# A twelve-layer network on one core: shorter inverse roots, the time mix as a pipeline over token groups, and another order of gating in the mixture ahead of it

## What was changed

There are three parts. First, every inverse root takes 8 small VectorE operations where it took 11, and where two roots were multiplied, one root of var * (1 + EPS) + EPS * EPS stands in for the pair.

```diff
 def rsqrt(dve, st, v, y, t):
-    st.done(dve.tensor_scalar(t.bitcast(I32), v.bitcast(I32), 1, None, ALU.logical_shift_right))
-    st.done(dve.tensor_scalar(y.bitcast(I32), t.bitcast(I32), -1.0, float(0x5F3759DF), ALU.mult, ALU.add))
-    for _ in range(3):
-        st.done(dve.scalar_tensor_tensor(t, y, -0.5, y, ALU.mult, ALU.mult))
-        st.done(dve.tensor_tensor(t, t, v, ALU.mult))
-        st.done(dve.scalar_tensor_tensor(y, t, 1.5, y, ALU.add, ALU.mult))
+    st.done(dve.tensor_scalar(y.bitcast(I32), v.bitcast(I32), -0.5, float(0x5F1FFFF9), ALU.mult, ALU.add))
+    st.done(dve.scalar_tensor_tensor(t, y, -FIRST_ROOT, y, ALU.mult, ALU.mult))
+    st.done(dve.tensor_tensor(t, t, v, ALU.mult))
+    st.done(dve.scalar_tensor_tensor(y, t, FIRST_ROOT * 2.38924456, y, ALU.add, ALU.mult))
+    st.done(dve.scalar_tensor_tensor(t, y, 0.375 ** 0.5, y, ALU.mult, ALU.mult))
+    st.done(dve.tensor_tensor(t, t, v, ALU.mult))
+    st.done(dve.scalar_tensor_tensor(t, t, -1.25 / 0.375 ** 0.5, t, ALU.add, ALU.mult))
+    st.done(dve.scalar_tensor_tensor(y, t, 1.875, y, ALU.add, ALU.mult))
...
 def front_stats(dve, st, k, g0, g1, inner=False):
...
-        st.done(dve.tensor_tensor(w, rstd, rstd, ALU.mult))
-        st.done(dve.tensor_tensor(w, w, var, ALU.mult))
-        st.done(dve.tensor_scalar(v, w, EPS, None, ALU.add))
-        rsqrt(dve, st, v, r2, t)
-        st.done(dve.tensor_tensor(both, rstd, r2, ALU.mult))
+        t, v, rstd = (sm[:, i:i + 5:4, lo:hi] for i in range(1, 4))
+        dve.tensor_scalar(v[:, 0], t[:, 0], EPS, None, ALU.add)
+        st.done(dve.tensor_scalar(v[:, 1], t[:, 0], 1.0 + EPS, EPS * EPS, ALU.mult, ALU.add))
+        rsqrt(dve, st, v, rstd, t)
```

```diff
-        self.batches = [(0, 1), (1, NG)] if lead or self.solo else [(early, NG)]
+        self.batches = [(0, 1), (1, 2), (2, NG)] if lead else [(0, 1), (1, NG)] if self.solo else [(early, NG)]
...
-    LEAD_TURN, LEAD_GLOWS = 11, {1: (1, 0), 2: (1, 1), 3: (1, 2)}
-    LEAD_LOGITS, LEAD_RATIOS = ((1, 3),), ((0, 0), (1, 5))
+    LEAD_TURN, LEAD_GLOWS = 10, {1: (0, 12), 2: (1, 1), 3: (1, 2)}
+    LEAD_LOGITS, LEAD_RATIOS = ((0, 14), (1, 4)), ((0, 0), (1, 1), (1, 11))
...
-        return 4 * self.nf - 1 + (0 if self.lead and g == 1 else 0)
+        return 4 * self.nf - 1 + (6 if self.lead and g == 1 else 0)
...
-            if s.lead and g == 1 and e == 0:
-                moe_top(dve, st, k, s, 1, NG, 1)
-            if len(s.batches) > 1 and g == 1 and e == 0:
-                moe_gates(dve, st, k, s, 1, NG, 1)
+            if s.lead and g == 1 and e in (0, 2):
+                moe_top(dve, st, k, s, *s.batches[1 + e // 2], 1 + e // 2)
+            if len(s.batches) > 1 and 0 < g < len(s.batches) and e == 0:
+                moe_gates(dve, st, k, s, *s.batches[g], g)
...
-                late = 0 if s.lead and g == 1 else 0
+                late = 4 if s.lead and g == 1 else 0
```

```diff
+    project(0, 0)
+    project(0, 1)
+    front_turn(pe, k, s.norm, NG - 1)
+    project(0, 2)
+    pe.wait_ge(s.norm.ready.sem, s.norm.ready.at(NG))
+    output(0, 0)
+    project(0, 3)
+    output(0, 1)
+    output(0, 2)
+    front_turn(pe, k, lower, 0, 0)
+    front_turn(pe, k, lower, 1, 1)
+    output(0, 3)
+    project(1, 0)
+    project(1, 1)
+    for g in (2, 3):
+        pe.wait_ge(s.o_used, g + 1)
+        front_turn(pe, k, lower, g, 4 + g)
+    project(1, 2)
+    output(1, 0)
+    output(1, 1)
+    project(1, 3)
+    output(1, 2)
+    output(1, 3)
...
+    def states(i, g):
+
+        n, cols = i * NG + g, slice(g * GW, (g + 1) * GW)
+        dve.wait_ge(s.k_out, n + 1)
+        dve.scalar_tensor_tensor(s.kk[:, cols], s.kk[:, cols], 1.0 - s.DECAY, k.ps[:, 3 * (g % 2) + 1, :],
+                                 ALU.mult, ALU.mult).then_inc(s.kv, 1)
+        dve.wait_ge(s.kv, n + 1)
+        begin = 0.0 if g % (NG // B) == 0 else s.states[:, g * GW - 1:g * GW]
+        st.done(dve.tensor_tensor_scan(s.states[:, cols], s.decay[:, :], s.kk[:, cols], begin, ALU.mult, ALU.add))
...
+    states(0, 0)
+    states(0, 1)
+    add(0, 0)
+    states(0, 2)
+    add(0, 1)
+    scales(0)
+    states(0, 3)
+    add(0, 2)
+    add(0, 3)
+    scales(1)
+    st.done(dve.tensor_tensor(k.x[:, :, :], k.x[:, :, :], s.h[:, :, :], ALU.add))
+    states(1, 0)
+    states(1, 1)
+    add(1, 0)
+    states(1, 2)
+    add(1, 1)
+    front_stats(dve, st, k, 0, 1)
+    front_rows(dve, k, s.nxt.norm, 0)
+    states(1, 3)
+    add(1, 2)
+    add(1, 3)
```

More of the change, by code:

```diff
@@ L23 @@
 EPS = 1e-5
+FIRST_ROOT = 0.703952253
 class Steps:
@@ L142, in row_stats @@
         st.done(last)
-    mean, rstd, d, v, t, v2, r2 = (sm[:, k, 0:n] for k in range(7))
+    mean, rstd, d, v, t, v2 = (sm[:, k, 0:n] for k in range(6))
     me, mo = stat[:, 0:n, 1], stat[:, 0:n, 4]
@@ L152, in row_stats @@
     st.done(dve.tensor_tensor(v, v, d, ALU.add))
-    st.done(dve.tensor_scalar(v2, v, EPS, None, ALU.add))
+    if inner:
+        st.done(dve.tensor_scalar(v2, v, 1.0 + EPS, EPS * EPS, ALU.mult, ALU.add))
+    else:
+        st.done(dve.tensor_scalar(v2, v, EPS, None, ALU.add))
     rsqrt(dve, st, v2, rstd, t)
[L155 to L160, removed]
     return mean, rstd
@@ L232, in front_stats @@
     st.done(ins)
[L233 to L236, removed]
-        st.done(dve.tensor_tensor(w, rstd, rstd, ALU.mult))
-        st.done(dve.tensor_tensor(w, w, var, ALU.mult))
-        st.done(dve.tensor_scalar(v, w, EPS, None, ALU.add))
-        rsqrt(dve, st, v, r2, t)
-        st.done(dve.tensor_tensor(both, rstd, r2, ALU.mult))
+    if not inner:
+        var, v, rstd, t = (sm[:, i, lo:hi] for i in range(1, 5))
+        st.done(dve.tensor_scalar(v, var, EPS, None, ALU.add))
+        rsqrt(dve, st, v, rstd, t)
+    else:
+        t, v, rstd = (sm[:, i:i + 5:4, lo:hi] for i in range(1, 4))
+        dve.tensor_scalar(v[:, 0], t[:, 0], EPS, None, ALU.add)
+        st.done(dve.tensor_scalar(v[:, 1], t[:, 0], 1.0 + EPS, EPS * EPS, ALU.mult, ALU.add))
+        rsqrt(dve, st, v, rstd, t)
 def front_rows(dve, k, norm, g, inner=False, plain=None):
@@ L295, in __init__ @@
         self.sparse = Sparse(k, w) if sparse else None
+        self.mixed = None
     TURN, OWN_TURN, OWN_GLOW, OWN_RATIOS = 2, 2, 6, ((0, 4), (1, 2))
-    LEAD_TURN, LEAD_GLOWS = 11, {1: (1, 0), 2: (1, 1), 3: (1, 2)}
-    LEAD_LOGITS, LEAD_RATIOS = ((1, 3),), ((0, 0), (1, 5))
+    LEAD_TURN, LEAD_GLOWS = 10, {1: (0, 12), 2: (1, 1), 3: (1, 2)}
+    LEAD_LOGITS, LEAD_RATIOS = ((0, 14), (1, 4)), ((0, 0), (1, 1), (1, 11))
     def finished(self):
@@ L436, in moe_tensor @@
     if not s.early and not s.lead:
-        keep_busy(pe, k, s.idle_bank, 40)
+        if s.mixed is None:
+            keep_busy(pe, k, s.idle_bank, 40)
         front_turn(pe, k, s.norm, 0)
@@ L447, in moe_tensor @@
         pe.wait_ge(s.hidden.sem, s.hidden.at(n + 1))
+        if n == 0 and s.mixed is not None:
+            pe.wait_ge(s.mixed, 2 * NG)
         if f == 0 and s.y_used.at(g * NE + e - 3) > 0:
@@ L534, in moe_vector @@
     elif s.solo:
-        front_stats(dve, st, k, 0, 1)
-        front_rows(dve, k, s.norm, 0)
+        if s.mixed is None:
+            front_stats(dve, st, k, 0, 1)
+            front_rows(dve, k, s.norm, 0)
         front_stats(dve, st, k, 1, NG)
@@ L560, in moe_vector @@
                     sparse_join(dve, st, k, s.prior, late)
-            if s.lead and g == 0 and e == 4:
-                front_stats(dve, st, k, 1, NG)
-                for late in range(1, NG):
+            if s.lead and g == 0 and e in (4, 5):
+                if e == 4:
+                    front_stats(dve, st, k, 1, NG)
+                for late in ((1,), (2, 3))[e - 4]:
                     front_rows(dve, k, s.norm, late)
-            if s.lead and g == 1 and e == 0:
-                moe_top(dve, st, k, s, 1, NG, 1)
-            if len(s.batches) > 1 and g == 1 and e == 0:
-                moe_gates(dve, st, k, s, 1, NG, 1)
+            if s.lead and g == 1 and e in (0, 2):
+                moe_top(dve, st, k, s, *s.batches[1 + e // 2], 1 + e // 2)
+            if len(s.batches) > 1 and 0 < g < len(s.batches) and e == 0:
+                moe_gates(dve, st, k, s, *s.batches[g], g)
             if w.b2 is not None:
@@ L1305, in __init__, with o_bank @@
         self.o_used = k.sem(f"{n}_o_used")
+        self.scaled = k.sem(f"{n}_scaled")
+        self.nxt = None
         _, self.h, self.kk, self.r, self.states, self.prod, self.decay = carve(
-            k.arena, (k.moe_floats,), (NT, D), (NT * P,), (NT * P,), (NT * P,), (NT * P,), (T,))
+            k.arena, (k.moe_floats,), (NT, D), (NT * P,), (NT * P,), (NT * P,), (NT * P,), (GW,))
         self.norm.plain = self.h
+    def o_bank(self, i, g):
+        return 6 + g % 2 if i == 0 or g < 2 else 2 + 3 * (g % 2)
@@ L1311, in mix_tensor @@
 def mix_tensor(pe, k, s):
-    w = s.w
+    w, lower = s.w, s.norms[1]
     pe.wait_ge(w.loaded, w.loads)
-    for i in range(s.LAYERS):
-        if i:
[L1316 to L1341, removed]
@@ L1361, in mix_vector, with project @@
```

(91 more changed lines are left out.)

## The program it belongs to

```python
x = x + 0.5 * moe(layernorm(x))                 # the third layer's first mixture: 8 experts, top 2
x = x + time_mix(layernorm(x))                  # adds what follows, of the normed x
x = x + 0.5 * moe(layernorm(x))                 # the third layer's second mixture

def moe(x):                                     # hidden width 256
    gates = top2(softmax(gelu(x @ wg1 + bg1) @ wg2))
    return sum(gates[e] * (gelu(x @ w_in[e]) @ w_out[e]) for e in range(8))

def time_mix(h):
    for i in range(2):
        n = layer_norm(h, w[i], b[i])
        kv, r = (n @ Wk[i].T) * (n @ Wv[i].T), sigmoid(n @ Wr[i].T)
        state[t] = 0.95 * state[t - 1] + 0.05 * kv[t]       # along the tokens, one sequence at a time
        h = h + (r * state) @ Wo[i].T
    return h
```

## The kernel as it stood

| what | value |
|---|---|
| time, median of 3 | 2228.19 us |
| time of the profiled execution | 2229.01 us |
| its span in the trace | 2227.3 us |
| TensorE busy | 2027.1 us (91%) |
| VectorE busy | 1492.5 us (67%) |
| ScalarE busy | 1004.6 us (45%) |
| chain that ended last, by engine | PE 80%, DVE 7%, ACT 4%, issue 3% |
| mean granted clock of the core | 0.96 |

### Its profile

The page is one execution under the profiler, slowest core; times in us unless marked ns, Lnnn a source line. Parts: engine busy times, 40 slices in busy tenths (PEclk is TensorE's granted clock), DMA queues, the critical chain, the costliest instruction groups (busy, mean ns, idle before and its releaser), DMA issues.

```text
span 2227.3 us, 39021 instructions
## 1 busy us (share of the span) xinstructions
PE 2027.1 (91%) x13210; PEld 1262.2 (57%) x13224; DVE 1492.5 (67%) x4290; ACT 1004.6 (45%) x1879; POOL 263.7 (12%) x408
## 2 busy tenths in 40 slices
PE   7999999997958889999999998778897899998898
PEld 3523333334748656666666665567574577774576
DVE  6679999976536566676676665445656655777786
ACT  4257767774314345555555553234332333432133
POOL 2262111110053200000000000333000000000000
PEclk9989999998988999999999999879998999999999
DMA  6210000000035400000000000246100000000000
GB/s 227 50 45 24 27 26 23 27 12 22 25 84 166 138 1 1 1 0 0 0 0 0 0 1 15 82 119 206 51 1 0 1 1 1 1 1 1 1 1 20
DMA packets 62913, 78.10 MB, mean 35 GB/s; under 512 B 18954, under 2 KB 36637, under 8 KB 62016
## 3 DMA queue, kind: packets, MB, share of 16 engines
q1 hardware_dynamic: 57536, 67.18, 9.8%
q0 software_dynamic: 4672, 8.99, 1.6%
q10 hardware_dynamic: 576, 0.26, 0.1%
HBM read 64.14 MB, written 10.88 MB: 34 GB/s over the span
## 4 chain that ended last, share of the span: by engine, by line
PE 80%; DVE 7%; ACT 4%; issue 3%; another core or an unknown queue 3%; DMA 1%; SPq 1%; ACTq 0%; POOL 0%; DVEq 0%; POOLq 0%
PE ps L451 12%; PE ps L433 12%; PE ps L1027 6%; PE ps L1061 6%; PE ps L2556 6%; PE ps L2519 5%; PE ps L2540 5%; PE ps L1044 4%; PE ps L829 3%; PE ps L840 2%; PE ps L1011 2%; PE ps L1993 2%; PE ps L1073 2%; ACT arena L1164 1%
## 5 line engine op out<-in xcount | busy, mean ns | idle before, releaser
L451 PEld LDWEIGHTS ps<-l_w,arena 128*128 128x128 f32 x2560 | 342.7, 196 | 220.3 <-issue 153.3
L451 PE MATMUL ps<-l_w,arena 128*128 128x128 f32 x2560 | 347.7, 280 | 56.8 <-ACT arena L502 48.0
L2806 DVE TENSOR_REDUCE arena<-ps 128x1 f32<-128x512 f32 x512 | 326.0, 685 | 39.9 <-PE ps L2519 39.9
L433 PE MATMUL ps<-xnT,l_w 128*128 128x512 f32 x640 | 339.8, 615 | 3.0 <-ACT xnT L265 3.0
L582 DVE SCALAR_TENSOR_TENSOR x<-ps,comb,x 128x128 f32<-128x128 f32 x576 | 162.2, 344 | 207.5 <-PE ps L451 140.5
L2711 ACT ACTIVATE arena<-ps 128x1024 f32<-128x1024 f32 x256 | 252.7, 1023 | 102.0 <-PE ps L2540 101.4
L1227 DVE TENSOR_REDUCE arena<-ps 128x1 f32<-128x128 f32 (+7 forms) x256 | 178.7, 750 | 159.1 <-PE ps L1033 159.1
L502 ACT ACTIVATE arena<-ps,l_b 128x512 f32<-128x512 f32 x192 | 131.5, 687 | 283.0 <-PE ps L433 216.8
L1164 ACT ACTIVATE arena<-ps,arena 128x128 f32<-128x128 f32 (+7 forms) x256 | 187.2, 746 | 13.2 <-DVE arena L1227 13.2
L1172 ACT ACTIVATE arena<-ps 128x512 f32<-128x512 f32 (+1 forms) x192 | 85.5, 489 | 231.4 <-PE ps L1044 231.3
L2519 PE MATMUL ps<-arena 72*128 72x512 bf16 x512 | 184.4, 389 | 1.6 <-DVE arena L2806 1.1
(11 more groups left out here) (446 smaller groups left out, 2724.1 us busy)
## 6 DMA issues: line engine op xcount, KB each, us to landing
arena<-in_l_w SPq DMA_DIRECT2D x124, 256.0 KB
l_w<-in_l_w SPq DMA_DIRECT2D x2, 2048.0 KB, 14.2
l_w<-in_l_w SPq DMA_DIRECT2D x4, 1024.0 KB, 12.5
arena<-s_parts_q SPq DMA_DIRECT2D x28, 144.0 KB
arena<-s_parts_k SPq DMA_DIRECT2D x28, 144.0 KB
arena<-l_y_rows SPq DMA_DIRECT2D x12, 256.0 KB
s_parts_q<-arena SPq DMA_DIRECT2D x6, 256.0 KB, 3.1
s_parts_k<-arena SPq DMA_DIRECT2D x2, 768.0 KB, 4.6
```

Of the source, the lines that this page charges most:

```text
L433: pe.matmul(k.ps[:, n % 2, :], w.w1[:, e, f * P:(f + 1) * P], k.xnT[:, g * GW:(g + 1) * GW], start=True, stop=True).then_inc(s.hidden_mm.s ...
L451: ins = pe.matmul(k.ps[:, 2 + e % 4, j * P:(j + 1) * P], w.h[:, n % 2, j * P:(j + 1) * P], w.w2[:, e, f, :], start=(f == 0 and j == 0), st ...
L2806: dve.tensor_reduce(s.nm2[:, place, qt, half:half + 1], k.ps[:, bank, :], AX.X, ALU.max, negate=True)\
```

## On the chip

The changed kernel took 2189.38 us (median of 9 runs, 2182.91 to 2194.08) where the kernel before, measured beside it, took 2227.36 us (median of 10 runs, 2216.61 to 2233.71).

A forecast was written before the change was run, and what follows sets the result against it. TensorE sets the kernel's end, but VectorE leads where the change acts; savings of 8.5, 13 and 4 us sum to 25.5 us, giving 2203 us, between 2193 and 2215 us in 8 of 10 cases.

The forecast's parts named there:

- the lead mixture: Moving the next step's first-group norm four experts later saves about 11 us, less 2.5 us for table changes: net 8.5 us.
- the time mix: Up to the next mixture's first group, 73 us pass; VectorE should lead with some 51 us of work: net 13 us.
- the inverse roots everywhere else: Each call loses three operations, 0.6 us; six or seven of some thirty calls on the path: 4 us.
- the allowance for stalls and clock: In the time mix, 3 to 5 us of stalls at the layer boundary and as much again for a slower clock.
- The feared half clock of the pipeline: In the time mix, TensorE's 32 us of matmuls become 64; could end near 2233 us; slower by over 0.2%: 0.03.
- the wait and its slow clock: In the lead mixture, TensorE's 8.2 us wait for rows plus some 3 us of slower clock vanish: about 11 us.
- another exchange of tables: In the lead mixture, a third round of gates makes ScalarE change between Exp and Gelu once more: some 2.5 us lost.

The follow-up runs named there:

- the pipeline: Only the new pipelined time mix, with old long roots and old gating, against the kernel before: 2213.05 us, ratio 0.9944.
- the gating part: Kernel before with only the lead mixture's gates in two pieces and the next step's group 0 norm four experts later: 2220.40 us, ratio 0.9983.
- the later norm alone: Kernel before with only the next step's group 0 norm moved four experts later in the lead mixture, gates unsplit: 2222.53 us, ratio 0.9983.

## Afterwards

### Why the prediction was right in direction and too small

The kernel became 38 us faster, with 25.5 us forecast as the sum of three terms: 8.5 us for the lead mixture, 13 us for the time mix and 4 us for the inverse roots everywhere else. Each part of the change was measured alone against the kernel before: the short roots 20.3 us (interval 14 to 26), the pipeline 12.5 us, the gating part 3.8 us. They add to 36.6 us; within these intervals no interplay of the parts shows.

**The main cause of the 38 us is the shorter inverse roots, 20.3 us of it, and the step that failed is their price.** The prediction gave a root on the path outside the two rebuilt stages "three operations, 0.6 us a call", on six or seven calls, 4 us, and counted the roots inside the two stages by their operations in the other terms. In the two profiles the stretch ahead of the lead mixture alone became 14.2 us shorter (11.9 us by the means of five kernels with the old roots and two with the new ones), and nothing but the roots had changed in it. The rest of the error lies in the time mix, told below; the lead mixture came out 1.2 us above its term.

The count was a small part of the miss. Followed piece by piece, the path of the kernel before holds nine root evaluations outside the lead mixture and the time mix, not six or seven: 5.4 us instead of 4 us. Inside the two stages it holds six, of which four make two double roots. All fifteen are worth 13.4 us by their lost operations: nine singles at 0.6 us, two doubles that lose 17 operations at 0.2 us each, two more singles.

The price was the larger part. TensorE waits for a root on the path, and after such a wait the granted clock was seen to fall to its lower level (1.2 GHz of 2.4) for a stretch. The trace shows it at the time mix's last group: before, after 3.37 us of waiting, 12 projection records took 8.12 us; with the roots alone shortened the wait was gone and they took 5.39 us. That the wait was the cause there was shown by filling it with 14 idle matmuls while the roots stayed long: 5.39 us again. Over the whole kernel the time at half clock was 179.8 us before and 154.4 us with the short roots alone. Taking half of TensorE's busy time inside those stretches as what they cost, that is 59.5 us against 50.7 us. Among the five profiles with the old roots this cost runs from 54.6 to 62.8 us, and in the changed kernel it is 48.4 us, so the sign is clear and the 8.8 us are good to some 4 us.

Lost operations and regained clock make 13.4 + 8.8 = 22.2 us, beside 20 to 23 us measured. That this fits so closely is in part luck: the two profiles from which the terms are taken lie 26.1 us apart, not 20 to 23 us. Of these 26.1 us, 9.8 us are less busy time of TensorE and 16.3 us less idling; 14 records are missing from the first profile, which can shift 3 us from one to the other.

The Trainium skill, in "TensorE: Matmul & The Clock Gate", under "Terms", takes the penalty as about the time in the slow state times one half at half rate. The 25.4 us less at half clock would be 12.7 us by that, an estimate. The busy-weighted 8.8 us is nearer to TensorE's 9.8 us less of busy time for the same instructions; the trace bears the rule out in kind and is lower, as TensorE was busy for only 119 of the 179.8 us at half clock before.

A fixed price per call on the old path also misses that roots come onto the path and leave it. By the new form each of the two double roots is one evaluation, which would make thirteen; with the short roots alone the path holds eleven, with the whole change twelve. When each root of the changed kernel was padded by 12 operations the path held twenty, and the kernel lost 62.5 us where twelve roots explain 29 us.

**The time mix: led by VectorE as forecast, with a term 4 to 6 us too small.** The prediction put VectorE's work, short roots included, at 51 us with 3 to 5 us of stalls and as much again for a slower clock, and 13 us saved of the 73 us up to the next mixture's first turn. Measured: 49.6 us busy in a window of 58.2 us, 5.8 us of waiting for outputs, and 17.2 us saved (73.1 to 55.9 us); the allowance for stalls and clock was too wide. The sum also took the next mixture's start as unchanged, but from VectorE's first work for its later groups to its first addition there it is 16.1 us now and was 19.4 us. From the lead mixture's last addition to the solo mixture's last, the kernel gained 19.3 us (323.4 to 304.1), while the short roots alone gained 9.6 us there and the pipeline alone, with long roots, 10.4 us. So the 12.5 us that the pipeline alone gave in the whole kernel's time don't confirm the 13 us, which had the short roots in them.

**The feared half clock of the pipeline did not decide.** The rival was that TensorE, two thirds busy and without its 76 idle matmuls, would drop to half clock and the kernel end near 2233 us. It did drop: a mean clock of 0.85 through the stage, 17.1 us at half clock from there to the end of the solo mixture (20.5 us before, with the idle matmuls). But VectorE led the stage and waited for TensorE's outputs 5.8 us in all, which bounds what the slower matmuls cost it directly. They were not free: ahead of the longest of these waits, 3.4 us, 6 projection records took 4.30 us instead of 2.74 us. And the idle matmuls had themselves kept TensorE busy for some 17 us of the old stage.

**The lead mixture: right in size, with the exchange of tables priced too high.** Forecast were 11 us for the wait and its slow clock, less 2.5 us for another exchange of tables: 8.5 us. The stage went from 134.9 to 125.2 us, 9.7 us. The extra exchange is there, two more table loads of 1.28 us each, but TensorE's waits for ScalarE in the stage rose only from 1.2 to 1.5 us. The wait of 8.2 us is gone through all of the parts together: the later norm alone leaves 3.2 us of it, the later norm with split gates 2.3 us and another wait of 1.1 us, the short roots alone 4.8 us. By itself the gating part made the stage 128.3 us, and the short roots 133.3 us. In the time of the whole kernel the gating part alone is 3.8 us, with an interval that reaches from 8 us to none. The later norm alone gave a stage of 130.5 us; the 2.2 us that the split adds are clock and not waiting (6.8 us against none at half clock; TensorE's waits for the turns are 3.2 against 3.4 us). Half of the 6.8 us stood behind the 24 short matmuls of the gates in one piece, with TensorE never idle. Four of five kernels with the gates in one piece had such 3.4 us, and none of three with 8 and 16 matmuls instead of 24. The kernel before is the one of the five without them, which fits its stage of 134.9 us beside 136.7 and 136.8 us in two others with the old gating. So the split, priced as a pure cost, most likely earned its exchange back.

What stays open: of the 11.9 us by which the short roots put the stretch up to the lead mixture ahead, seven roots' lost operations explain 4.2 us. TensorE's idle time in it is 140.2 to 142.1 us in the five profiles with long roots and 135.1 and 136.5 us in the two with short ones, so some 5.6 us is less idling, beyond their scatter. The other 6.3 us is less busy time for the same matmuls: 1399.2 to 1408.3 us with long roots, 1398.8 and 1396.1 us with short ones. This has the sign of regained clock, but it scatters by 9 us among kernels that are alike there, so its size is not settled by two profiles.

### What to carry to other kernels

A chain of small VectorE operations for which TensorE waits can cost twice: its own length, and slower matmuls behind the wait. Price it with both, and look in the trace at how long the same records took ahead of the wait and behind it. Look at the clock behind runs of very short matmuls too, even where TensorE is never idle. When a helper is called at many stage boundaries, shortening it can be worth more than rebuilding one stage: here three or more operations less in each inverse root gave 20 us and a new pipeline of two layers 12.5 us. Where stages repeat within fractions of a microsecond, compare their lengths in single profiles; the time of a whole kernel with 10 us of scatter can't resolve a change of 3 us.

### What the runs showed of the hardware

- Behind an idle time of 3.37 us the granted clock fell: the next 12 records took 8.12 us instead of 5.39 us. Fourteen idle bf16 matmuls of 512 columns (3.19 us) in that gap kept it up.
- The clock also fell without any idle time: behind 24 very short matmuls for the gates (2.84 us in all), 3.4 us ran at half clock in four of five kernels. With the same matmuls in two separate runs it fell behind them in none of three kernels.
- A small VectorE operation of a root on 4 to 16 values per partition took 160 to 176 ns and followed its predecessor by 0.2 us: a root over 8 values in two rows costs hardly more than one over 4 (166 against 161 ns an operation). So one wide root in place of two is worth nearly all of the second.
- A scan over 512 columns took 1254 ns and one over 1024 columns 2291 ns, so cutting a scan in two costs some 0.1 us per piece, little beside what the overlap gave.
- Two more table loads of ScalarE (1.28 us each) in the lead mixture lengthened TensorE's waits for ScalarE by 0.3 us.
